# Eight half chunks ahead of the first pass instead of six, five of them kept in SBUF, and products without use before them

## The edit

- `NPRE` goes from 6 to 8 and `NEV`, the number of half chunks whose results ScalarE keeps in SBUF, from 3 to 5. Half chunks 0 to 4 are multiplied ahead of the transposes of tile 2, 5 to 7 ahead of those of tile 3. The planner that orders the engines' work (`plan`) counts with the new `NPRE`.
- ScalarE's copies move: 0 and 1 ahead of step V1 of tile 2, 2 behind it, 3 and 4 behind V2.
- `warm` (products whose result is not used) reads another tile; 24 of them come ahead of the transposes of tile 1 and 6 behind.
- The weight buffers of the first 18 loads form a ring of nine; before it was nine loads, then a ring of six.
- The slots in which sums of down weights are made (`W_UNIT`) are spaced differently, none in more than three units in a row where before it was up to five.
- At the start of the down product the last sum of h is loaded behind the loads of piece 5 and stored behind those of piece 6, not ahead of both.
- For the last row tile, before, VectorE scales each half and adds yb, then ScalarE adds the bias. Now the first half goes that way, while ScalarE scales the second half and adds its bias, and VectorE then adds yb to it.

```diff
--- before.py
+++ after.py
@@ -37,7 +37,8 @@
 UNIT_LOAD = [i for i, gs in enumerate(gs for gs, sps in BLOCKS for _ in sps) for _ in gs]
 NWP = 6
 NE = 3
-NPRE = 6
+NPRE = 8
+NEV = NPRE - 3
 def load_of(u, r):
 
     return 4 * UNIT_LOAD[u] + r
@@ -48,7 +49,15 @@
     for _r in range(4):
         LAST[load_of(_u, _r)] = 4 * _u + _r
 
-BUF = [n if n < NWP + NE else (n - NWP - NE) % NWP for n in range(NL)]
+def w_buf(n):
+
+    if n >= 2 * (NWP + NE):
+        return (n - NWP - NE) % NWP
+    m = n % (NWP + NE)
+    return m if m >= NWP else (m + NWP // 2) % NWP
+
+
+BUF = [w_buf(n) for n in range(NL)]
 PREV = [max([m for m in range(n) if BUF[m] == BUF[n]], default=-1) for n in range(NL)]
 
 
@@ -158,12 +167,14 @@
 X_PREV = {i: (i - 4 if i < 7 else i - 3) for i in range(4, NT)}
 X_NEXT = {X_PREV[i]: i for i in X_PREV}
 VEC, SCA, TEN = plan()
+assert all(q > LAST[2 * (NWP + NE) - 1] for q in range(NSLOT) for i, k in SCA[q]
+           if k == CV and i == 2 * 4)
 Y_AT = {i: q for q in range(NSLOT) for i, k in VEC[q] if k == YY}
 V_AT = {i: q for q in range(NSLOT) for i, k in SCA[q] if k == V2}
 for _q in range(NSLOT):
     _i = 4 * UNITS[_q // 4][0] + 3
     assert any(i == _i for _p in range(_q + 1) for i, _ in TEN[_p]), _q
-assert [i for i, _ in TEN[0]][:4] == [0, 1, 2, 3] and NPRE == 6
+assert [i for i, _ in TEN[0]][:4] == [0, 1, 2, 3] and NPRE == 8
 assert (2, V1) in SCA[0] and (2, V2) in SCA[0]
 
 
@@ -181,8 +192,8 @@
 COMB = {M5: 0, M7: 1, M6: 2, M1: 3, M2: 4}
 
 NWI = NCH // 2
-W_UNIT = ([16 + 13 * k // 9 for k in range(10)] + [31, 34, 36, 39]
-          + [41 + 21 * k // 17 for k in range(18)])
+W_UNIT = [16, 17, 18, 20, 21, 23, 24, 26, 27, 29, 31, 33, 35, 37, 39, 40,
+          42, 43, 45, 46, 48, 49, 51, 52, 53, 55, 56, 57, 59, 60, 61, 62]
 assert len(set(W_UNIT)) == NWI
 W_AT = {u: k for k, u in enumerate(W_UNIT)}
 WSLOT = {M5: 0, M1: 1, M3: 2, M6: 3, M7: 4, M4: 5}
@@ -304,7 +315,8 @@
                   R3 + 8192 * i if i < NWP else R2_ + 32768 + 8192 * (i - NWP))
                for i in range(NWP + NE)]
         h = [AA(f"h{i}", 4 * G, BF16, R4 + 4096 * i) for i in range(3)]
-        ev = [AA(f"ev{i}", G, F32, R4 + 8192 + 2048 * i) for i in range(3)]
+        ev = [AA(f"ev{i}", G, F32, R4 + 12288 + 2048 * i if i < 4 else R4 + 8192)
+              for i in range(NEV)]
         habs = AA("habs", 4 * G, BF16, R4 + 12288)
         mx = AA("mx", 2 * G, BF16, R4 + 16384)
         mn = AA("mn", 2 * G, BF16, R4 + 18432)
@@ -563,14 +575,19 @@
             load_pb(3)
             load_pb(4)
             load_pa(4)
-            load_aw(NA - 1)
-            store_aw(NA - 1)
             for n in range(NPB, NP * NPC):
                 load_pb(n)
                 load_pa(n)
+                if n == NPB:
+                    load_aw(NA - 1)
+                if n == NPB + 1:
+                    store_aw(NA - 1)
             i = NT - 1
             for c in range(2):
-                y.wait_ge(s_oa, 2 * i + c + 1)
+                if c == 0:
+                    y.wait_ge(s_oa, 2 * i + 2)
+                else:
+                    y.wait_ge(s_o, 3 * i + 3)
                 y.dma_start(out=out_d[i * 128:i * 128 + 128, c * HD:(c + 1) * HD],
                             in_=C[NP - 1][1, c][3][:, :]).then_inc(d_ol, 16)
             for i in range(4):
@@ -663,7 +680,7 @@
             def warm(n):
 
                 for _ in range(n):
-                    t.matmul(gp[0][:, G // 2:G], eye[:, :], vT[:, 0:G // 2],
+                    t.matmul(gp[0][:, G // 2:G], eye[:, :], w1b[:, 0:G // 2],
                              start=True, stop=True, skip_group_check=True)
 
             def first_rows(q):
@@ -680,7 +697,7 @@
                                       wp[:, 256 * k + o:256 * k + o + 128], mv,
                                       start=(k == 0), stop=(k == KT - 1),
                                       skip_group_check=True)
-                if q < 3:
+                if q < NEV:
                     mm.then_inc(s_pre, 1)
 
             for u in range(NU):
@@ -688,13 +705,18 @@
                 for r in range(4):
                     q = 4 * u + r
                     for i, _ in TEN[q]:
-                        if i in (2, 3):
-                            for j in range(3 * i - 6, 3 * i - 3):
-                                first_rows(j)
+                        if i == 1:
+                            t.wait_ge(d_cg, 32)
+                            t.wait_ge(s_v, 4 * i + 1)
+                            warm(24)
+                        for j in {2: range(5), 3: range(5, NPRE)}.get(i, ()):
+                            first_rows(j)
                         if i == 3:
                             t.wait_ge(s_y, 2 * i + 1)
                             warm(12)
                         transposes(i)
+                        if i == 1:
+                            warm(6)
                         if i == 3:
                             warm(6)
                     n = load_of(u, r)
@@ -930,9 +952,14 @@
                                                ALU.mult, ALU.subtract,
                                                reverse1=True).then_inc(s_o, 1)
                         v.wait_ge(d_yb[yi], 16 * (i // 2 + 1 if yi < 2 else 1))
-                    v.scalar_tensor_tensor(zc, zc, rz[:, i:i + 1],
-                                           yb[yi][:, c * HD:(c + 1) * HD],
-                                           ALU.mult, ALU.add).then_inc(s_o, 1)
+                    if i == NT - 1 and c == 1:
+                        v.wait_ge(s_oa, 2 * NT - 1)
+                        v.tensor_tensor(zc, zc, yb[yi][:, c * HD:(c + 1) * HD],
+                                        ALU.add).then_inc(s_o, 1)
+                    else:
+                        v.scalar_tensor_tensor(zc, zc, rz[:, i:i + 1],
+                                               yb[yi][:, c * HD:(c + 1) * HD],
+                                               ALU.mult, ALU.add).then_inc(s_o, 1)
 
             for P in range(NP):
                 z0 = 8 * PRODS * P
@@ -1044,8 +1071,8 @@
             def keep(j):
 
                 s.wait_ge(s_pre, j + 1)
-                s.copy(ev[j][:, 0:G // 2], gp[j][:, 0:G // 2]).then_inc(s_ev, 1)
-                s.copy(ev[j][:, G // 2:G], pp[j][:, 0:G // 2]).then_inc(s_ev, 1)
+                s.copy(ev[j][:, 0:G // 2], gp[j % 3][:, 0:G // 2]).then_inc(s_ev, 1)
+                s.copy(ev[j][:, G // 2:G], pp[j % 3][:, 0:G // 2]).then_inc(s_ev, 1)
 
             def copy_v(i):
 
@@ -1078,19 +1105,22 @@
             nj += 1
             for q in range(NSLOT):
                 for i, step in SCA[q]:
-                    attn(i, step)
                     if (i, step) == (2, V1):
                         keep(0)
                         keep(1)
+                    attn(i, step)
+                    if (i, step) == (2, V1):
+                        keep(2)
                     if (i, step) == (2, V2):
-                        keep(2)
+                        keep(3)
+                        keep(4)
                 if q % 4 == 2 and q // 4 in W_AT:
                     cast_w(W_AT[q // 4])
                 s.wait_ge(s_gu, q + 1)
                 if q >= 2:
                     s.wait_ge(s_h, q - 1)
                 c0 = 0
-                if q < 3:
+                if q < NEV:
                     c0 = G // 2
                     s.activation(sg[q % 2][:, 0:c0], ev[q][:, 0:c0], AF.Silu)
                 s.activation(sg[q % 2][:, c0:G], gp[q % 3][:, c0:G],
@@ -1107,6 +1137,16 @@
                              scale=-0.5).then_inc(s_rz, 1)
 
             def finish(i):
+                if i == NT - 1:
+                    zc = C[i // 8][1, 1][3][:, :]
+                    s.wait_ge(s_o, 3 * i + 1)
+                    s.activation(zc, zc, AF.Identity, bias=nbz[:, i:i + 1],
+                                 scale=rz[:, i:i + 1]).then_inc(s_oa, 1)
+                    zc = C[i // 8][1, 0][3][:, :]
+                    s.wait_ge(s_o, 3 * i + 2)
+                    s.activation(zc, zc, AF.Identity,
+                                 bias=nbz[:, i:i + 1]).then_inc(s_oa, 1)
+                    return
                 for c in range(2):
                     zc = C[i // 8][i // 4 % 2, c][i % 4][:, :]
                     s.wait_ge(s_o, 3 * i + 2 + c)
```

## What the kernel has to compute

```python
x = x + _layernorm(_L0_attn_ref(_layernorm(x)), ...)   # decay matrices, weight, bias
x = x + _layernorm(_L0_ffn_ref(_layernorm(x)), ...)

# attention: out = einsum('bes,st->bet', x, Wr + Wc) + bias, with
# Wr[i, j] = w0[i] * dv0**(j - i), Wc[i, j] = w1[j] * dv1**(j - i) for j >= i, else 0
# ffn: x is (4, 4096, 2048) float32, w_gate and w_up are (2048, 8192), w_down (8192, 2048)
h = silu(einsum('bsh,hi->bsi', x, w_gate)) * einsum('bsh,hi->bsi', x, w_up)
h_sparse = _sparsify_2to4(h)           # of each 4 neighbours the 2 largest by magnitude
return einsum('bsi,ih->bsh', h_sparse, w_down)
```

## The kernel as it stood

| what | value |
|---|---|
| time, median of 3 runs | 2706.1 us (2684.72, 2706.1 and 2915.31) |
| the profiled execution's own time | 2679.5 us |
| its span on the slowest core (core 4) | 2677.8 us; the other cores 2661.7 to 2675.7 us |
| TensorE (PE) busy | 2570.9 us, 96% |
| VectorE (DVE) busy | 1289.3 us, 48% |
| ScalarE (ACT) busy | 608.2 us, 23% |
| granted TensorE clock, 80 to 100 us | 0.84 of full speed |
| granted TensorE clock, mean of the span | 0.995 |
| chain that ended last | PE 90%, DMA 4%, DVE 3% |
| first slot begins | 114.0 us |

### Its profile

The page is one execution under the profiler, slowest core; times in us unless marked ns, Lnnn a source line. Parts: engine busy times, 40 slices in busy tenths (PEclk is TensorE's granted clock), DMA queues, the critical chain, the costliest instruction groups (busy, mean ns, idle before and its releaser), DMA issues.

```text
span 2677.8 us, 31514 instructions; the slowest of 8 cores (2661.7 to 2677.8 us)
## 1 busy us (share of the span) xinstructions
PE 2570.9 (96%) x12242; PEld 1191.7 (45%) x12242; DVE 1289.3 (48%) x1397; ACT 608.2 (23%) x841; POOL 144.0 (5%) x269
## 2 busy tenths in 40 slices
PE   0799999999999999999999999999999999999998
PEld 0644444444444444444444444444434444444443
DVE  7989888554555444544455556554200124200135
ACT  5867786411111101101111111111000001200003
POOL 1110000000000000000000000000000000000001
PEclk9999999999999999999999999999999999999999
DMA  9899677769999999998798987875898968987956
GB/s 190 177 204 199 148 164 154 166 153 237 213 213 217 222 209 211 204 210 205 176 222 175 261 212 197 227 197 176 263 335 251 238 237 295 327 320 198 247 230 220
DMA packets 131569, 582.47 MB, mean 218 GB/s; under 512 B 10208, under 2 KB 10208, under 8 KB 115040
## 3 DMA queue, kind: packets, MB, share of 16 engines
q1 hardware_dynamic: 61008, 370.21, 41.5%
q0 software_dynamic: 45328, 159.92, 36.6%
q10 hardware_dynamic: 25088, 50.33, 7.5%
HBM read 548.44 MB, written 159.38 MB: 264 GB/s over the span
## 4 chain that ended last, share of the span: by engine, by line
PE 90%; DMA 4%; DVE 3%; issue 1%; ACT 1%; SPq 0%; DVEq 0%; ACTq 0%
PE ps L713 31%; PE ps L716 31%; PE ps L743 26%; DMA wf<-wd 2%; DMA aw<-hsd 1%; DMA pa<-hcd 1%; DVE S L799 1%; PE ps L659 0%; DMA xt<-x 0%; DVE S L806 0%; DVE S L787 0%; DVE S L810 0%; DMA hsd<-h 0%; DVE xt L823 0%; DVE S L793 0%
## 5 line engine op out<-in xcount | busy, mean ns | idle before, releaser
L713 PE MATMUL ps<-vT,wpk 128*128 128x512 bf16 (+1 forms) x4096 | 1538.2, 377 | 8.4 <-DVE h L873 8.3
L716 PE MATMUL ps<-vT,wpk 128*128 128x512 bf16 (+1 forms) x4096 | 1538.1, 377 | 0.0
L743 PE MATMUL ps<-pb,pa 128*128 128x512 bf16 x3584 | 776.7, 380 | 6.1 <-DMA pa<-hcd 6.1
L713 PEld LDWEIGHTS ps<-vT,wpk 128*128 128x128 bf16 x4096 | 401.0, 98 | 481.8 <-issue 11.0
L716 PEld LDWEIGHTS ps<-vT,wpk 128*128 128x128 bf16 x4096 | 401.0, 98 | 472.0 <-issue 1.1
L743 PEld LDWEIGHTS ps<-pb,pa 128*128 128x128 bf16 x3584 | 351.3, 98 | 431.4 <-issue 10.4
L873 DVE TENSOR_TENSOR h<-sg,ps 128x512 bf16<-128x512 f32 (+1 forms) x256 | 174.7, 683 | 647.4 <-ACT sg L1096 643.2
L1096 ACT ACTIVATE sg<-ps 128x512 f32<-128x512 f32 (+1 forms) x256 | 151.9, 594 | 1211.1 <-PE ps L716 1209.4
L905 DVE TENSOR_TENSOR ch<-ch,ps 128x512 f32<-128x512 f32 x64 | 43.7, 683 | 399.0 <-ACT ch L1125 219.9
L596 POOL DMA_DIRECT2D wpk<-gu x208 | 110.6, 536 | 1635.5 <-PE ps L716 1562.6
L1125 ACT COPY ch<-ps 128x512 f32<-128x512 f32 x64 | 37.5, 586 | 371.2 <-PE ps L743 371.2
(11 more groups left out here) (77 smaller groups left out, 1149.5 us busy)
## 6 DMA issues: line engine op xcount, KB each, us to landing
wpk<-gu POOLq DMA_DIRECT2D x208, 512.0 KB, 17.0
pb<-wdc SPq DMA_DIRECT2D x48, 2048.0 KB, 14.0
wf<-wd SPq DMA_DIRECT2D x32, 2048.0 KB, 17.3
wdc<-wo ACTq DMA_DIRECT2D x32, 1536.0 KB, 25.6
pa<-hcd SPq DMA_DIRECT2D x40, 1024.0 KB, 11.5
hsd<-h SPq DMA_DIRECT2D x64, 512.0 KB, 9.3
aw<-hsd SPq DMA_DIRECT2D x32, 1024.0 KB, 19.1
hcd<-aw SPq DMA_DIRECT2D x16, 1536.0 KB, 20.2
```

Of the source, the lines that this page charges most:

```text
L713: t.matmul(gp[q % 3][:, c0:G], wp[:, 256 * k:256 * k + 128], mv, start=(k == 0), stop=(k == KT - 1), skip_group_check=True)
L716: mm = t.matmul(pp[q % 3][:, c0:G], wp[:, 256 * k + 128:256 * k + 256], mv, start=(k == 0), stop=(k == KT - 1), skip_group_check=True)
L743: mm = t.matmul(bank[i], pa[n % NPB][:, c * G + rt * 128:c * G + rt * 128 + 128], pb[n % NPB][:, c * HD + q * 512:c * HD + q * 512 + 512], ...
```

## Measured

New time over old: 0.9927, so faster.

The change took the kernel from a median of 2684.2 us to one of 2668.1 us, both over 8 runs. The ratio is 0.9927 with a 95% interval of 0.9899 to 0.9954: 0.5 to 1.0% faster. The profiled execution after has a span of 2661.6 us on its slowest core, again core 4, where the one before had 2677.8 us.

The account below looks back on a forecast made before the run. TensorE, busy for 96% of the span, was taken as the bound. Savings of 5.5 + 6.3 + 4 + 1, about 17 us, take 2679.5 to 2662 us; timed runs lie higher, so 2668 us, range 2650 to 2698 us.

Parts of the forecast that it names:

- The opening: Gaps before the transposes of tiles 2 and 3: two more half chunks there take 7 us off the slots, 5.5 net.
- The 1.5 us: Opening: what VectorE's queue there should give back of the 7 us that two half chunks take off the following pass.
- The weights that come no earlier: First chunks: DMA engines are full (share 1.03), so weights asked for 7 us earlier come no earlier; no separate size.
- that way to the other side: Opening: late weights plus a low clock in the first gap delay transposes and later attention, giving about 2700 us.
- The clock in the first gap: Gap of 18.9 us from 77.6 us: five half chunks fit only if products without use raise the clock, as expected.
- The 22 us: First gap: time of five half chunks at the pace of the 13.39 us row, against 17.5 us at full clock.
- the two rows: Opening profile: three half chunks in 13.39 us at reduced clock, three in 11.70 us, read as 3.5 to 3.9 each.
- The spacing of the weight sums: TensorE's wait for VectorE, itself held 18.5 us by down weights: new spacing should remove the whole 6.3 us.
- The load order: TensorE's 6.1 us wait for an activation load: issuing one load ahead of the last sum saves some 4 us.
- The last tile: Kernel's end: two ScalarE writes, 2.34 us, become one of each engine in parallel, 1 us less.

## Looking back

### Why the prediction was right, and where a step was wrong

The prediction was 2668 us, in a range from 2650 to 2698 us; measured were 2668.1 us. The total is right, and so is the direction. But of the four terms that make it up one had the wrong sign on the slowest core and two were too small, and their errors cancelled, so that the total agrees to a microsecond is luck.

The main cause of the gain is that two stalls of TensorE late in the kernel are gone: the one for `h` (the gated product that VectorE makes) around 1350 us, where VectorE waited 18.5 us for down weights, and the one for a load in the down product. Together they had cost core 4 17.3 us. With the new spacing of the weight sums, the new load order of the last sum and the new last tile, but with the old opening (six half chunks, three kept in SBUF), the kernel took 0.9942 of the time before (0.9909 to 0.9975). With the opening as well it took 0.9927 (0.9899 to 0.9954). With the opening alone it took 1.0010 (0.9985 to 1.0034). The gain came from the parts of the change that its title does not name.

- **The opening, predicted as 5.5 us less: this step failed.** The argument was that two more half chunks (a half chunk is one weight chunk multiplied with 256 of its 512 rows), 3.5 us each, come off the slots and that VectorE's queue takes 1.5 us of this back. Most of the 7 us do come off: a core without long waits runs its slots in 1755.7 us where the best core took 1762.3 us before, and 1761.0 us with the new spacing alone. The 1.5 us is shown by no run: TensorE's waits for VectorE up to 232 us were 2.0 us on every core before and 0.8 to 2.9 us after. And on the slowest core nothing was left of the term. Of core 4's 9.0 us in the slots the stall that left them is 8.2 us, so the opening brought 0.8 us there, and the slots began 3.1 us later: together 2.3 us more instead of 5.5 us less. Three things ate it. The transposes of tiles 2 and 3 came later (97.9 against 96.5 us and 114.1 against 112.1 us), for 0.9 us of it because the transposes of tile 1 already were 0.9 us late in that execution. The idle time ahead of the transposes of tile 3 grew from 0.9 to 3.4 us, and TensorE fell to half clock and stayed there into the first slot. And the weight chunks came too late by 5.4 us.
- **The weights that come no earlier.** The prediction had named this as the way in which the time could end on the other side, since the DMA share is 1.03 while the first chunks run. It happened, only smaller: 0 to 6.0 us of waiting a core between 233 and 261 us, where that way to the other side had put some 30 us on the whole. (Of core 4's three waits, 5.4 us, the last one of 1.6 us stands right behind transposes and may be for their copy.) With half the bytes in 15 of the weight loads the waits were gone on all eight cores. It should have stood in the sum and not beside it.
- **The clock in the first gap.** The prediction put five half chunks at 17.5 us at full clock and at 22 us at the pace of a row of three that took 13.39 us, and expected the products without use to raise the clock. They did in part: the five took 17.6 us on three cores and 18.3 to 19.6 us on the others; without the 30 products 19.1 to 20.4 us. The 22 us was too slow a bound: it scales up a loss that fell once, at the start of the stretch. The three lost about 2.8 us on core 4 (13.39 against 10.64 us), and the five without the 30 products lost 2.8 us there too (20.39 against 17.63 us). Also, the two rows that were named for "3.5 to 3.9 us" a half chunk give 3.9 and 4.5 us; 3.5 us is what it takes at full clock, 17.63 us for five.
- **The spacing of the weight sums, predicted as 6.3 us less.** The mechanism was right and the size too small: on core 4 the stall had cost 8.2 us, as 1.9 us were lost to the low clock that followed the wait (0.51 of full speed from 1355 to 1360 us). Alone it gave only 0.9981 (0.9929 to 1.0033), because the wait in the down product rose with it, from 777.0 to 782.2 us of down product in the mean.
- **The load order, predicted as 4 us of the 6.1.** Right mechanism, too small again: core 4's down product fell by 9.1 us, from 782.4 to 773.3 us, with 3 us lost to the low clock behind the wait of 6.1 (0.60 from 1960 to 1965 us). Alone it gave 0.9972 (0.9961 to 0.9983), and the down product took 773.3 or 773.4 us on every core. It also keeps the gain of the spacing: with the spacing alone the down product had taken back what the slots won.
- **The last tile, predicted as 1 us less:** 12.5 us from the last down product to the end became 11.3 us, on every core.

The terms for core 4 were thus -5.5, -6.3, -4 and -1, and came out as +2.3, -8.2, -9.1 and -1.2 us. This is the account of one execution of each kernel, on its slowest core, and the opening's term is what is left when the stall is taken off. What the opening is worth on top of the rest stays open within 0 to 4 us: the two ratios differ by 0.0015, or 4 us, with intervals that overlap, and undisturbed cores by 0.6 us in the mean, in separate sets of runs, which for the kernel before differed by as much as 3.7 us. Measured on one chip, the changed kernel with half the bytes in 15 weight loads, so without waits for weights, was 2.5 us faster in the mean of the undisturbed cores than the one with the old opening (2657.5 against 2660.0 us). Why the down product waits longer when only the spacing is changed was not tested. A guess is that the cores then reach it together: their first down products lie within 5 us of each other in that kernel and within 10 us before.

### What to carry to other kernels

Where the slowest of several cores is the metric, take the stalls that make some cores slower before the work that all cores share: the opening gave the average core 5 us and the kernel nothing that could be told from the noise while those stalls stood. Price a stall of TensorE by the products that are missing in the window around it and not by its wait alone, and when work is moved earlier in a stretch in which the DMA engines are full, put into the sum when its data can arrive. A queue that must wait for another engine's result (here the store of the last sum) should hold the transfers that do not depend on it ahead of that wait.

### What the runs showed of the hardware

- A wait of 6.3 us cost 8.2 us and one of 6.1 us cost 9.1 us, as the granted clock was lower behind them: 0.51 of full speed from 1355 to 1360 us, and 0.60 from 1960 to 1965 us.
- From 140 to 260 us the queue of the weight loads moved 14.12 MB on core 4 before and 13.91 MB after, with the DMA share at 1.02 to 1.04. A chunk is 1.05 MB in SBUF (2.1 MB in DRAM, cast by the DMA), so one came every 8.9 to 9.0 us, while a slot takes 6.9 us: group 0 alone uses weights faster than they come. The larger ring raised the time to landing of loads issued from 196 to 204 us from 21.1 to 59.3 us and brought no more bytes.
- In the kernel before, with 12 products without use ahead of an idle gap of at most 1.4 us, the transposes of tile 3 behind it ran at full clock on every core (1.05 us). After, with the same 12 and a gap of 3.3 to 3.4 us, some cores had dropped to half clock (1.86 or 1.87 us on cores 1, 3, 4 and 6) and others had not (1.05 to 1.07 us on cores 0, 2 and 5; core 7, with 1.34 us, lies between).
